# Expert rows loaded in 32-element pieces and transposed by VectorE instead of TensorE, in a gated cross-attention block with a mixture of experts

## The diff under test

The 256 columns of a tile of rows are loaded by eight DMAs, one for each half `k` and each 32 columns of it, in pieces of 32 floats, 288 pieces to a DMA; the weights and token numbers by three more. VectorE turns each half in blocks of 32 x 32 into `x_turned`, at step 6 of the tile before, and the copies read that. The six TensorE transposes are gone. The three weight loads of expert 2 are issued by SyncE, behind the first padding.

```diff
+Q = 32
+NB = LR // Q
+QUADS = P // Q
-        xs_t = sb("xs_t", [P, CH, ROW])
+        xs_t = sb("xs_t", [P, KC, NB, Q])
+        x_turned = sb("x_turned", [P, KC, NB, Q])
+        meta_t = sb("meta_t", [P, CH, 2])
 ...
+        def turned(k):
+            return x_turned[:, k, :, :].rearrange("p b n -> p (b n)")[:, 0:TR]
 ...
             def load_rows(row, t):
-                sp.dma_start(xs_t[0:TC, :, :], tile_of(row)).then_inc(in_xs, 16)
+                src = xs[bass.ds(row, LR), 0:D].rearrange("(b p) (k a j) -> k a p b j", p=Q, k=KC, j=Q)
+                for k in range(KC):
+                    for a in range(QUADS):
+                        sp.dma_start(xs_t[a * Q:(a + 1) * Q, k, :, :], src[k, a]).then_inc(in_xs[k], 16)
+                for c in range(CH):
+                    sp.dma_start(meta_t[0:TC, c, :], xs[bass.ds(row + c * TU, TC), W_COL:W_COL + 2]).then_inc(in_meta, 16)
 ...
-            sp.wait_ge(in_xs, 2 * 16)
+            for k in range(KC):
+                sp.wait_ge(in_xs[k], 2 * QUADS * 16)
+            sp.wait_ge(in_meta, 2 * CH * 16)
             for e in range(SP_PADS):
                 n = sp.value_load(cnt_i[0:1, e:e + 1], min_val=0, max_val=NTOK)
                 sp.dma_start(tile_of(n + e * REGION), pads).then_inc(pads_sent[0], 16)
+            for k in range(3):
+                sp.wait_ge(split_lo, 6 + 2 * k + 2)
+                load_weight(2, k)
             sp.wait_ge(pads_sent[0], SP_PADS * 16)
 ...
             def upper_x(t, k):
-                act.wait_ge(xt_ps, 2 * t + (k + 1))
-                act.copy(xt[:, 0, k, :], ps[6 + k][:, 0:TR]).then_inc(xt_hi, 1)
+                act.wait_ge(xt_turned, 2 * t + (k + 1))
+                act.copy(xt[:, 0, k, :], turned(k)).then_inc(xt_hi, 1)
 ...
-                if load and first:
-                    act.wait_ge(xt_ps, 2 * KC)
-                    for k in range(3):
-                        next_weight(split[0], k)
 ...
-            def rows_t(t, first=False):
 ...
-            rows_t(0, True)
 ...
-                    if i == 6:
-                        if first:
-                            rows_t(1, True)
-                        else:
-                            rows_t(t)
 ...
             def lower_x(t, k):
-                dve.tensor_tensor(xt[:, 1, k, :], ps[6 + k][:, 0:TR], xt[:, 0, k, :].bitcast(F32), ALU.subtract)\
+                dve.tensor_tensor(xt[:, 1, k, :], turned(k), xt[:, 0, k, :].bitcast(F32), ALU.subtract)\
                     .then_inc(xt_lo, 1)
+            def turn(t, k):
+                dve.wait_ge(in_xs[k], QUADS * 16 * t + QUADS * 16)
+                dve.transpose(x_turned[:, k, :, :].rearrange("p b n -> p (b n)"),
+                              xs_t[:, k, :, :].rearrange("p b n -> p (b n)")).then_inc(xt_turned, 1)
 ...
+            for k in range(KC):
+                turn(0, k)
             for k in range(KC):
                 lower_x(0, k)
 ...
                     if i in (4, 5) and not first:
                         weigh(t, before, i - 4)
+                    if i == 6:
+                        for k in range(KC):
+                            turn(t + 1, k)
                 take_meta(t + 1)
```

More of the change, by code:

```diff
@@ L205, in moe_block @@
         pads_sent = [sem(f"pads_sent{n}") for n in range(2)]
-        in_xs = sem("in_xs")
+        in_xs = [sem(f"in_xs{k}") for k in range(KC)]
+        in_meta = sem("in_meta")
         added = sem("added")
@@ L271, in moe_block @@
         xs_free = sem("xs_free")
-        xt_ps = sem("xt_ps")
+        xt_turned = sem("xt_turned")
         xt_hi = sem("xt_hi")
@@ L967, in values @@
                 mm.then_inc(o_ps, 1)
-            def rows_t(t, first=False):
-                if first:
-                    pe.wait_ge(in_xs, 16 * (t + 1))
-                else:
[L973 to L980, removed]
             def attend(t, g, r, b_scores, b_values):
@@ L1423, in lower_x @@
                 dve.wait_ge(xt_hi, 2 * t + (k + 1))
-                dve.tensor_tensor(xt[:, 1, k, :], ps[6 + k][:, 0:TR], xt[:, 0, k, :].bitcast(F32), ALU.subtract)\
+                dve.tensor_tensor(xt[:, 1, k, :], turned(k), xt[:, 0, k, :].bitcast(F32), ALU.subtract)\
                     .then_inc(xt_lo, 1)
+            def turn(t, k):
+                dve.wait_ge(in_xs[k], QUADS * 16 * t + QUADS * 16)
+                dve.transpose(x_turned[:, k, :, :].rearrange("p b n -> p (b n)"),
+                              xs_t[:, k, :, :].rearrange("p b n -> p (b n)")).then_inc(xt_turned, 1)
             def take_meta(t):
+                dve.wait_ge(in_meta, CH * 16 * t + CH * 16)
                 dve.tensor_scalar(meta[0:TU, bass.ds(META * t + META, CH)],
-                                  xs_t[0:TU, :, W_COL:W_COL + 1].rearrange("p c o -> p (c o)"), tg[0:TU, 1:2], None,
+                                  meta_t[0:TU, :, 0:1].rearrange("p c o -> p (c o)"), tg[0:TU, 1:2], None,
                                   ALU.mult)
                 dve.tensor_copy(meta[0:TU, bass.ds(META * t + META + CH, CH)].bitcast(I32),
-                                xs_t[0:TU, :, TOK_COL:TOK_COL + 1].bitcast(I32).rearrange("p c o -> p (c o)"))\
+                                meta_t[0:TU, :, 1:2].bitcast(I32).rearrange("p c o -> p (c o)"))\
                     .then_inc(xs_free, 1)
+            for k in range(KC):
+                turn(0, k)
             for k in range(KC):
```

## The computation

```python
def _moe_forward(x, gate_w, wg, wu, wd):          # 2048 rows of 256; 8 experts, inner size 1024
    x_flat = x.reshape(-1, h)
    logits = x_flat @ gate_w.T
    top_v, top_i = jax.lax.top_k(logits, 2)
    probs = jax.nn.softmax(top_v, axis=-1)
    combine = jnp.einsum('tk,tke->et', probs, jax.nn.one_hot(top_i, 8))
    def body(acc, ws):
        wge, wue, wde, we = ws
        hidden = jax.nn.silu(x_flat @ wge.T) * (x_flat @ wue.T)
        return (acc + we[:, None] * (hidden @ wde.T), None)
    ...
x = x + tanh(g_xattn) * cross_attention(layernorm(x), ctx)     # 16 heads of 16, 77 keys
x = x + tanh(g_ffn) * _moe_forward(layernorm(x))
```

## Baseline

| | |
|---|---|
| median of 3 runs | 525.38 us (525.18 to 527.21) |
| profiled execution, time / span | 525.51 / 523.9 us |
| TensorE (PE) busy | 475.3 us, 91% |
| VectorE (DVE) / ScalarE (ACT) busy | 324.3 us, 62% / 263.5 us, 50% |
| matmuls L1077 + L1087 on the chain that ended last | 36% + 18% |
| issues of `xs_t<-xs` (SyncE) | 17, 297.0 KB each, 3.1 us to landing |
| longest wait of L1077 for `hid` (L1475), 160 to 524 us | 1.5 us |
| busy in 228 to 248 us (PE / DVE / ACT; DMA share) | 20.00 / 15.04 / 12.30 us; 0.47 |

### Its profile

One profiled execution on the slowest core, in us unless ns is written; L12 is line 12 of the kernel. 1 busy time (PEld: TensorE's weight loads), 2 busy tenths in 40 slices (PEclk: granted clock), 3 DMA queues, 4 the chain that ended last, 5 costly groups with the idle time before them and its releaser, 6 DMA issues.

```text
span 523.9 us, 10836 instructions
## 1 busy us (share of the span) xinstructions
PE 475.3 (91%) x3442; PEld 440.4 (84%) x3443; DVE 324.3 (62%) x822; ACT 263.5 (50%) x586; POOL 205.3 (39%) x207
## 2 busy tenths in 40 slices
PE   0898989999998698999999999999999999999970
PEld 0565777787787588999999999999999999999960
DVE  3795776785877484566567467467468458444440
ACT  2544676566565463465464465455455455343430
POOL 6496545558767572214124124024024033033033
PEclk9999999999999699999999999999999999999995
DMA  8940000009111427626226226226225321121121
GB/s 274 336 140 0 1 0 2 2 21 342 42 41 60 170 84 224 257 45 217 63 44 201 83 47 181 98 45 184 100 45 175 110 45 11 34 45 12 31 23 16
DMA packets 18977, 50.45 MB, mean 96 GB/s; under 512 B 3520, under 2 KB 11584, under 8 KB 15616
## 3 DMA queue, kind: packets, MB, share of 16 engines
q1 hardware_dynamic: 8288, 19.87, 11.4%
q10 hardware_dynamic: 3168, 19.82, 10.9%
q0 software_dynamic: 7488, 10.35, 10.4%
HBM read 33.94 MB, written 16.62 MB: 97 GB/s over the span
## 4 chain that ended last, share of the span: by engine, by line
PE 57%; POOL 1%; DMA 1%; issue 1%; ACTq 1%; DVE 1%; ACT 0%; DVEq 0%; POOLq 0%
PE ps L1077 36%; PE ps L1087 18%; PE ps L1100 2%; PE ps L978 2%; POOL xs L485 1%; POOL out L570 1%; DMA xs<-big,slot 1%; ACTq L763 1%; DMA xs_t<-xs 1%; DVE hid L1475 0%; ACT xt L738 0%; ACTq L804 0%; DVEq L1542 0%; DVE xt L1424 0%; DVE y L1494 0%
## 5 line engine op out<-in xcount | busy, mean ns | idle before, releaser
L1077 PE MATMUL ps<-xt,w_hi 128*128 128x282 f32 x1024 | 197.8, 297 | 2.6 <-DVE hid L1475 2.6
L570 POOL DMA_INDIRECT out<-y,idx x48 | 74.7, 1555 | 230.7 <-DVE y L1494 222.8
L1077 PEld LDWEIGHTS ps<-xt,w_hi 128*128 128x128 f32 x1024 | 155.8, 191 | 3.1 <-DVE hid L1475 3.1
L1087 PE MATMUL ps<-ht,w_hi 128*128 128x282 f32 x512 | 118.9, 293 | 0.8 <-DVE ht L1480 0.8
L1077 PE MATMUL ps<-xt,w_lo 128*128 128x282 f32 x512 | 109.0, 294 | 0.0
L1475 DVE TENSOR_TENSOR hid<-sg,ps 128x282 f32<-128x282 f32 x128 | 57.2, 447 | 68.8 <-ACT sg L747 67.5
L747 ACT ACTIVATE sg<-ps 128x282 f32<-128x282 f32 x128 | 52.2, 408 | 92.1 <-PE ps L1077 92.0
L1087 PEld LDWEIGHTS ps<-ht,w_hi 128*128 128x128 f32 x512 | 88.2, 189 | 1.0 <-DVE ht L1480 1.0
L1077 PEld LDWEIGHTS ps<-xt,w_lo 128*128 128x128 f32 x512 | 82.6, 191 | 0.0
L1480 DVE TENSOR_TENSOR ht<-hid,ht 128x282 fp32r<-128x282 f32 x128 | 57.7, 451 | 39.0 <-ACT ht L751 36.9
L751 ACT CAST ht<-hid 128x282 fp32r<-128x282 f32 x128 | 54.9, 429 | 44.1 <-DVE hid L1475 44.1
(11 more groups left out here) (164 smaller groups left out, 587.2 us busy)
## 6 DMA issues: line engine op xcount, KB each, us to landing
w_raw<-in_wg_t ACTq DMA_DIRECT2D x6, 1024.0 KB, 4.8
w_raw<-in_wu_t ACTq DMA_DIRECT2D x6, 1024.0 KB, 4.9
w_raw<-in_wd_t ACTq DMA_DIRECT2D x6, 1024.0 KB, 5.7
xs_t<-xs SPq DMA_DIRECT2D x17, 297.0 KB, 3.1
xs<-pad_rows SPq DMA_DIRECT2D x12, 297.0 KB, 9.3
x_all<-in_x SPq DMA_DIRECT2D x4, 512.0 KB, 7.6
w_raw<-in_wg_t SPq DMA_DIRECT2D x2, 1024.0 KB, 6.0
w_raw<-in_wu_t SPq DMA_DIRECT2D x2, 1024.0 KB, 9.0
```

Of the source, the lines that this page charges most:

```text
L570: pool.indirect_dma_start(out_rows, bass.IndirectOffsetOnAxis(ap=idx[0:TC, c:c + 1], axis=0), y[0:TC, c, :], None, bounds_check=NTOK - 1, ...
L1077: mm = pe.matmul(ps[2 * (i % 2) + m][:, 0:TR], lhsT=w[:, m, k * FI + i * P:k * FI + (i + 1) * P], rhs=xt[:, part, k, :], start=(k == 0 and ...
L1087: mm = pe.matmul(ps[4 + c][:, 0:TR], lhsT=w[:, 2, j * D + c * P:j * D + (c + 1) * P], rhs=ht[:, part, j, :], start=(j == 0 and part == 0 a ...
```

## Forecast, written ahead of the run

TensorE was taken to set the pace, busy 20.00 of 20 us. Gross gain about 10 us, less 1 to 2 us at tile 1 and up to 2 at tile 2, net 6 to 7: 519 us, range 514.5 to 528.

## Measured

Faster: a run takes 0.72% less time than it did.

The changed kernel takes 522.45 us (median of 7 runs, 521.73 to 524.44) against 525.87 us for the kernel before, timed beside it (median of 7): a ratio of 0.9928, 95% interval 0.9907 to 0.9949. By the ratio that is 3.8 us faster (2.7 to 4.9). The profiled execution has a span of 520.8 us, against 523.9 before.

A forecast was written before the change was run, and what follows sets the result against it.

The forecast's parts named there:

- what leaves TensorE's queue is gained as long as other engines end in time: Tiles 0 to 15: removing six TensorE transposes a tile gains 0.49 us in steady tiles, 0.71 in tile 0, 8.1 us together.
- the turns fit on VectorE: Every tile: two added VectorE transposes of some 0.5 us each fit, VectorE being busy 15 of 20 us in the fullest.
- the first set of transposes, ahead of tile 0: Before tile 0: removing the first set of TensorE transposes gains about 0.5 us.
- tile 1 would lose 1 to 2 us by its later rows: Tile 1: no slack, TensorE used its rows at once; a load landing perhaps 7 us after its start loses 1 to 2 us.
- tile 2 would lose up to 2 us, behind the later padding: Tile 2: its row load stands behind the later padding, losing up to 2 us more.
- a piece of 128 bytes costs 29 ns: Row loads: 29 ns a packet, so 2304 pieces make about 4.2 us over 16 engines, hidden under the issues.
- the feared case: Tiles 1 and 2: pieces cost twice or more, two stalls of 5 to 8 us, about 531 us; slower by over 0.5%: 0.17.
- The weight loads moved to SyncE: Behind tile 0: ScalarE's weight loads removed; the last held its queue 1.96 us, and TensorE waited 1.5 us for `hid`.

## Afterwards

### Why the kernel is 0.7% faster, and why not by twice that

The main cause of the measured 3.4 us is that six transposes a tile left the queue of TensorE, the engine that sets the pace. They took 0.49 us in a steady tile, and the time from one tile to the next became 0.53 us shorter where VectorE has room (19.95 to 19.42 us). With six transposes of a constant put back on TensorE in each of tiles 1 to 15, and all else as changed, the kernel took as long as the kernel before (ratio 1.000, 0.9981 to 1.0018).

The prediction was 519 us, in a range of 514.5 to 528. The measured 522.45 us lies in the range, but the gain is about half of the 6 to 7 us that were forecast. Point by point:

- That what leaves TensorE's queue is gained as long as other engines end in time: right. It was put at 8.1 us for tiles 0 to 15, and the condition failed in part of them.
- That the turns fit on VectorE, as it is busy 15 of 20 us in the fullest tile: this is the step that failed. The turns cost a little less than estimated (0.83 us for both, against some 0.5 each). But the share of a tile hides its steps. In the first tile of experts 1 to 6 ScalarE and VectorE also split the next weights into an upper and a lower part. In such a tile VectorE works without a gap at steps 4 and 5 (in tile 4 the four instructions of step 5 fill 280.56 to 282.81 us, 2.25 us), where TensorE takes 1.56 + 0.78 = 2.34 us for a step. At step 6 a product, a split, a lower part and the two turns take from 282.81 to 285.49 us, 2.7 us, and the next tile's input is late: the copy on ScalarE waited for the turn, and TensorE for the copy. Those six tiles gained 0.14 us each in place of 0.49, 2.1 us short in all. With the split of step 6 cut from 1.22 us to 0.21, so that most of that lower part was not made, the interval behind each of them fell from 19.87 to 19.45 us and the kernel to 519.81 us (ratio 0.9876, against 0.9928 for the change). With the turns one step earlier, behind the unbroken work of step 5, it rose to 20.5 us and the kernel took 525.42 us. The Trainium skill, in "Perfetto Trace Analysis", section "Identifying the Most-Contended Engine", holds that for VectorE the occupancy is also a fair measure of how close it is to roofline. Here it was 64% of the span and 84% of 228 to 248 us (16.75 of 20 us), and yet TensorE waited, through ScalarE's copy, for VectorE; so the work has to be laid out by step.
- That the first set of transposes, ahead of tile 0, would be worth about 0.5 us: wrong in sign. The last scatter ahead of tile 1 started 1.45 us later. VectorE's turns for tile 0 take 0.83 us in front of the slots (where each row is to go) that this scatter needs. In all six kernels with the new load the slots came 3.3 us after the choice of experts, in the two with the old one 2.3 us. Another 0.41 us was there before that: 0.15 us from early on, and 0.25 us with a TensorE clock that fell to 1.2 GHz 2 to 3 us sooner. Neither is shown to be the change's. No run tested this step alone.
- That tile 1 would lose 1 to 2 us by its later rows: right in size, and in part in its reason. From the last scatter to the six transposes of the outputs at step 3 of tile 1, 2.2 us of transposes and waits were to go, and 0.74 us were gained, so 1.5 us were lost. TensorE waited 0.73 us there because rows were late, and 0.70 us more at the start of the tile, for which the profile names no engine; that part stays open. The last rows were there 6.9 us after the first issue, against 7 estimated.
- That tile 2 would lose up to 2 us, behind the later padding: the size was right, the reason was not. From step 3 of tile 1 to step 3 of tile 2 it took 1.24 us more where 0.49 us was to go, so 1.7 us were lost. The load started at 214.50 us, as the load of before did at 214.30. The 3 MB of expert 2's weights stood ahead of it, and its eight issues took 9.66 us against 3.86. With those weights issued behind it that interval fell from 21.20 to 19.32 us, and the kernel took 521.28 us (ratio 0.9906). How the loss divides between tiles 1 and 2 is that of one execution: in two others TensorE's clock fell to 1.2 GHz at tile 1, which cost 1.3 us there and was had back at tile 2. The sum of both was the same within 0.1 us.
- That a piece of 128 bytes costs 29 ns: too high. It was read from packets of several sizes, some of them larger. In 229 to 237 us, where one load of rows was nearly alone, its 2,747 packets (most of them the pieces) took 0.295 x 16 x 8 = 37.8 us, 13.8 ns each. So the feared case, in which pieces cost double, was far away; the 45,000 more packets raised the share of the DMA engines from 0.47 to 0.50 in 228 to 248 us, and a load of rows was limited by its issues (3.86 to 5.41 us for eight, against 37.8 / 16 = 2.4 us of moving).
- The weight loads moved to SyncE were counted as 1.5 us. Alone, in the kernel before, that move brought a ratio of 0.9974 (0.9956 to 0.9991), but its profiled execution was no shorter than that of before, so its worth is not settled. Beside the changed row loads it is needed: with ScalarE issuing them again the padding moved together with the weights and landed 14.0 us after its issue and not 4.2, tile 2 came 4.3 us later, and the ratio was 1.000.

The sum in the trace: 10.1 us gross (8.1 + 0.5 + 1.5), less the 1.5 and 1.7 us lost at tiles 1 and 2, makes 6.9, as forecast; 2.1 us less in the tiles with weight splits, 1.95 less at the start (0.5 expected, 1.45 lost) and 0.2 more in the rest make 3.1 us, the difference of the two spans. The 1.5 us for the moved weight loads is the prediction's own figure. The parts are those of single executions, and one execution differs from another by a microsecond or more, so they add up to the result only roughly.

### What to carry to other kernels

Work taken from a saturated engine is gained only where the engine that inherits it has room in that very step: lay its work of each step beside the pace of the saturated engine, not its share of a stage. A load that has no slack should be issued ahead of bulk transfers, whatever queue those are on; and a transfer on which a later issue waits (here the padding) counts as one. When many small issues replace one, check the first tiles, where nothing is prefetched.

### What the runs showed of the hardware

- In a load of 2,304 pieces of 128 bytes, nearly alone on the DMA engines, a packet took 13.8 ns of an engine. The load was bound by its eight issues (0.48 to 0.68 us each on average), not by the moving (2.4 us).
- Issues of SyncE grew from 0.48 to 1.2 us each on average while 3 MB of weights were in front of them in the same queue (9.66 us for eight). With the same weights issued by ScalarE 16 us before, the eight took 3.98 us; with them issued behind, 3.95 us.
- A VectorE transpose of 128 x 288 floats in blocks of 32 x 32 took 0.47 us (median of 34; 0.43 to 0.48), two back to back 0.83 us.
- Padding of two times 297 KB landed 14.0 us after its issue when ScalarE had just issued 3 MB of weights, and 4.2 us after it when those were issued behind it.
- TensorE idled 0.70 to 0.77 us at the start of tile 1 in each of the six kernels with the new load, and 0.53 to 0.57 us at the start of six tiles in the kernel with the turns one step earlier, and the profile puts this down to no other engine. The cause stays open.
- After idle times of 0.72 and 1.22 us at tile 1 TensorE's granted clock was 0.50 (1.2 GHz) in 208 to 210 us, and after 0.72 and 0.90 us it was 0.50 in 206 to 208 us. After 0.70 and 0.73 us, in the changed kernel, it stayed at 1.00 (2.4 GHz).
